# Mixture of experts: the inputs of experts 0, 1, 4 and 6 picked on TensorE by one-hot matrices, the others gathered

### What is the reference?

```python
xn = (xf - mu) / jnp.sqrt(var + 1e-05) * ln_gamma + ln_beta
logits = jnp.clip(xn @ Wr.T, -CLAMP, CLAMP)
...
top_p, top_i = jax.lax.top_k(probs, K)
...
order = jnp.argsort(experts, stable=True)
...
rank = jnp.arange(Sslots, dtype=counts.dtype) - offsets[e_s]
cap = max(1, math.ceil(math.ceil(T * K * CF) / E))
kept = rank < cap
pos = jnp.where(kept, rank, cap)
buf = jnp.zeros((E, cap, D), x.dtype).at[e_s, pos].set(xn[t_s], mode='drop')
gu = jnp.einsum('ecd,efd->ecf', buf, W12)
g, u = (gu[..., :D_FF], gu[..., D_FF:])
h = jax.nn.silu(g) * u
y = jnp.einsum('ecf,edf->ecd', h, W3)
y_slot = y[e_s, jnp.minimum(pos, cap - 1)] * (w_s * kept.astype(x.dtype))[:, None]
out = jnp.zeros((T, D), x.dtype).at[t_s].add(y_slot)
...
x = x + jnp.tanh(g_ffn[1]) * out
```

### What was edited?

For experts 0, 1, 4 and 6 TensorE picks the rows: z is kept in SBUF in a high and a low part (`zhl`), VectorE (for expert 0 partly GpSimd) makes eight one-hot tiles of an expert, and 16 products of 320 columns or less give the turned rows. `reach(i)` cuts the tiles that cannot reach every slot. Only experts 2, 3, 5 and 7 are gathered: six gathers before the first add, then two after each of the first three experts' adds. The slot lists are made within expert 0's first product, with the one-hots as moving operand, then copied and turned. Weights are split by chunk, and waited for by chunk.

```diff
+TURN = (2, 3, 4, 5, 0, 1, 6, 7)
+POOL_OH = (0, 1)
+PICKS = (0, 1, 4, 6)
+GATHERS = tuple(e for e in range(NE) if e not in PICKS)
+FETCHES = (6, 2, 2, 2, 0, 0, 0, 0, 0)
...
+def reach(i):
+    return min(CAP, (i + 1) * P)
...
 # GpSimd
+            pool.wait_ge(place_ready, 1)
+            for i in POOL_OH:
+                n = reach(i)
+                pool.tensor_scalar(picks[:, i, 0:n], slot_no[:, 0:n], place_e[:, i, 0:1], None, ALU.is_equal)\
+                    .then_inc(pick_pool, 1)
...
             pool.wait_ge(rows_out, 16 * NB)
-            for e in range(XG + 1):
-                gather(e)
+            pool.wait_ge(rows_known, 1)
+            for n in range(FETCHES[0]):
+                fetch(*fetches[n])
             pool.wait_ge(out_init, 16 * NB)
             for e in range(NE):
                 scatter(e)
-                if e + XG + 1 < NE:
-                    gather(e + XG + 1)
+                done = sum(FETCHES[:e + 1])
+                for n in range(done, done + FETCHES[e + 1]):
+                    fetch(*fetches[n])
...
 # ScalarE: after zT of each batch
+                    act.activation(zhl[:, 0, tiles, :], z["n"][:, tiles, :], ACT.Copy).then_inc(zh_ready, 1)
...
 # TensorE
+            keep_clock(5, 2)
             pe.wait_ge(mask_ready, 1)
...
             ins.then_inc(rank_psum, 1)
+            keep_clock(2, 2)
+            def pick(e):
...
+                for j, i in enumerate(TURN):
...
+                    n = reach(i)
+                    pe.matmul(bank[6][:, 0:n], zhl[:, 0, i, :], picks[:, i, 0:n], start=(j == 0), stop=False)
+                    pe.matmul(bank[6][:, 0:n], zhl[:, 1, i, :], picks[:, i, 0:n], start=False, stop=(j == NT - 1))\
+                        .then_inc(picked, 1)
+            def slots():
...
+                for j, (k, i) in enumerate(order):
+                    n = reach(i)
+                    ins = pe.matmul(SLOTS[0:3 * NE, 0:n], vals[:, k, i, :, :].rearrange("p e v -> p (e v)"),
+                                    onehot[:, k, i, 0:n], start=(j == 0), stop=(j == len(order) - 1))
+                ins.then_inc(slots_sum, 1)
...
             def up(e):
                 for c in range(NF):
                     n = NF * e + c
-                    if c == 2 and e < NE - 1:
-                        turn_rows(e + 1)
-                        if e:
+                    if e == 0 and c == 2:
+                        slots()
+                    if e == 0 and c == 3:
+                        turn_slots()
+                    if c == 2 and 1 <= e < NE - 1:
+                        pick(e + 1) if e + 1 in PICKS else turn_rows(e + 1)
+                        if e > 1:
                             down(e - 1, [0])
+                    if e >= 2:
+                        pe.wait_ge(wl_ready, NF * (e - 2) + c + 1)
...
-            keep_clock(6, 2)
-            turn_rows(0)
+            pick(0)
             for e in range(NE - 1):
                 up(e)
-                if e:
+                if e == 0:
+                    pick(1)
+                    down(0, range(NC))
+                if e > 1:
                     down(e - 1, [1, 2])
...
 # VectorE
+            pick_tiles(0, range(NT))
...
+            dve.wait_ge(pos_ready, 1)
+            slot_tiles(range(TOPK * NT - POOL_HOT))
             split_xgT(0)
             for e in range(NE):
                 for c in range(NF):
+                    if e == 0 and c:
+                        pick_tiles(1, (range(0, 3), range(3, 6), range(6, NT))[c - 1])
+                    if e == 0 and c == 2:
+                        take_slots()
+                    if e and e + 1 in PICKS and c < 2:
+                        pick_tiles(e + 1, range(NT // 2 * c, NT // 2 * (c + 1)))
                     dve.wait_ge(silu_e, n + 1)
```

More of the change, by code:

```diff
@@ L39 @@
 NF = FF // P
-WP = 2 * FF // NF
 TOPK = 2
@@ L45 @@
 POOL_HOT = 2
+TURN = (2, 3, 4, 5, 0, 1, 6, 7)
[3 more added lines that the diff above has]
+FETCHES = (6, 2, 2, 2, 0, 0, 0, 0, 0)
 POOL_N = NB - 2
 WR = 3
-XG = 4
 EPS = 1e-5
@@ L92, in build @@
         x0 = sb("x0", [P, NT, P])
-        keys = sb("keys", [P, NB * NJ, P])
-        keysT = sb("keysT", [P, NB, KEYS])
         sm = sb("sm", [P, N_SMALL])
@@ L140, in build @@
         he = room[:, 0:2 * NF * CAP].rearrange("p (n c s) -> p n c s", n=2, c=NF)
-        xg = room[:, 2560:2560 + XG * 384].rearrange("p (n c d) -> p n c d", n=XG, c=3)
+        xg = room[:, 2560:2560 + len(GATHERS) * 384].rearrange("p (n c d) -> p n c d", n=len(GATHERS), c=3)
         ye = x1[:, 0:6, :].rearrange("p (n c) d -> p n c d", n=2)
@@ L211, in build @@
         mask16 = rt("mask16", NT, NE, dt=F16)
+        place_e = rt("place_e", NT, NE)
+        slot_vals = sb("slot_vals", [3 * NE, CAP])
         vals = rt("vals", TOPK, NT, NE, 3, dt=F16)
@@ L225, in build @@
         whl32, xhl32 = whl[:, :, :, :].bitcast(F32), xhl[:, :, :, :].bitcast(F32)
+        with nc.sbuf_tensor("keys", [P, NB * NJ, P], F32) as keys, nc.sbuf_tensor("keysT", [P, NB, KEYS], F32) as keysT:
+            pass
+        picks = sb("picks", [P, NT, CAP], F32R)
+        zhl = sb("zhl", [P, 2, NT, P], F32R)
+        zh32 = zhl[:, 0, :, :].bitcast(F32)
         xgT = sb("xgT", [P, CAP])
@@ L232, in build @@
                              "keysT_in", "wqv_in"))
-        w12_in = [sem(f"w12_in{e}") for e in range(NE)]
+        w12_in = [sem(f"w12_in{n}") for n in range(WR)]
         w3_in = [sem(f"w3_in{e}") for e in range(NE)]
@@ L268, in build @@
         out_init, rows_out = sem("out_init"), sem("rows_out")
[L269 to L273, removed]
+        rows_known, xgT_psum = sem("rows_known"), sem("xgT_psum")
+        gathered = [sem(f"gathered{n}") for n in range(len(GATHERS))]
+        zh_ready, zl_pool, zl_ready, place_ready, pick_ready, pick_pool, picked = (
+            sem(n) for n in ("zh_ready", "zl_pool", "zl_ready", "place_ready", "pick_ready", "pick_pool", "picked"))
+        pos_ready, tokens_ready, onehot_ready, onehot_pool, slots_sum, slots_row, slots_psum, slots_ready = (
+            sem(n) for n in ("pos_ready", "tokens_ready", "onehot_ready", "onehot_pool", "slots_sum", "slots_row",
+                             "slots_psum", "slots_ready"))
+        xgT_ready, gu_e, silu_e, h_e, y_psum, y_ready = (
+            sem(n) for n in ("xgT_ready", "gu_e", "silu_e", "h_e", "y_psum", "y_ready"))
         added = sem("added")
@@ L287, in build, with slot_col, pair @@
         HQ_ORDER = (1, 0, 2, 3, 4, 5)
-        SLOT_BANK = (7, 5, 4)
+        SLOTS = bank[7]
+        def slot_col(c):
+            return SLOTS[0:SC[c][1], CAP + 3 * NE * c:CAP + 3 * NE * (c + 1)]
+        def pair(w, c):
+            return w.rearrange("p (u f) -> p u f", u=2)[:, :, c * P:(c + 1) * P]
+        def reach(i):
+            return min(CAP, (i + 1) * P)
         Y_BANK = {NE - 3: (5, 7, 0), NE - 1: (5, 6, 7)}
@@ L329, in load_w12 @@
                     sp.wait_ge(wl_pool, n + 1) if n < 2 else sp.wait_ge(wl_ready, NF * (n - 1))
-                sp.dma_start(w12[:, e % WR, :], w12_T[:, e, :]).then_inc(w12_in[e], 16)
+                sp.dma_start(w12[:, e % WR, :], w12_T[:, e, :]).then_inc(w12_in[e % WR], 16)
             for e in range(NE):
@@ L397, in _ @@
             for e in range(2):
-                pool.wait_ge(w12_in[e], 16)
+                pool.wait_ge(w12_in[e % WR], 16)
                 pool.tensor_scalar(whl[:, e, 0, :], w12[:, e, :], 1.0, 0.0, ALU.mult, ALU.add).then_inc(wh_pool, 1)
@@ L427, in _ @@
                     pool_normalise("n", b - 1, x3)
+            for b in range(POOL_N):
+                tiles = slice(b * TPB, (b + 1) * TPB)
+                pool.wait_ge(zh_ready, b + 1)
+                pool.tensor_tensor(zhl[:, 1, tiles, :], z["n"][:, tiles, :], zh32[:, tiles, :], ALU.subtract)\
+                    .then_inc(zl_pool, 1)
             pool.wait_ge(c16_in_s, 16)
@@ L434, in _, with fetch @@
                                chosen[:, :, :, :].rearrange("p k i e -> p k (i e)"), ALU.mult).then_inc(tokens_ready, 1)
+            pool.wait_ge(place_ready, 1)
[3 more added lines that the diff above has]
+                    .then_inc(pick_pool, 1)
             pool.wait_ge(pos_ready, 1)
             for i in range(NT - POOL_HOT, NT):
[L438 to L450, removed]
+                n = reach(i)
+                pool.tensor_scalar(onehot[:, TOPK - 1, i, 0:n], slot_no[:, 0:n], pos[:, TOPK - 1, i:i + 1], None,
+                                   ALU.is_equal).then_inc(onehot_pool, 1)
+            def fetch(e, c):
+                n, m = GATHERS.index(e), SC[c][1]
+                pool.indirect_dma_start(xg[0:m, n, c, :], None, z_rows,
+                                        bass.IndirectOffsetOnAxis(ap=idx_g[0:m, c, e:e + 1], axis=0))\
+                    .then_inc(gathered[n], 16)
             def scatter(e):
@@ L462, in scatter @@
                                             compute_op=ALU.add).then_inc(added, 16)
+            fetches = [(e, c) for e in GATHERS for c in range(NC)]
```

(117 more changed lines are left out.)

### What does the profiler show before the change?

The page is one execution under the profiler, slowest core; times in us unless marked ns, Lnnn a source line. Parts: engine busy times, 40 slices in busy tenths (PEclk is TensorE's granted clock), DMA queues, the critical chain, the costliest instruction groups (busy, mean ns, idle before and its releaser), DMA issues.

```text
span 213.5 us, 2953 instructions
## 1 busy us (share of the span) xinstructions
PE 156.4 (73%) x944; PEld 125.8 (59%) x944; DVE 118.0 (55%) x409; ACT 90.1 (42%) x222; POOL 99.8 (47%) x112
## 2 busy tenths in 40 slices
PE   0389958869456978999952986999999969956000
PEld 0156746746334647878831755899899958855000
DVE  4666896568889985567759601465446544020000
ACT  5708535368231265455232002567756855032000
POOL 1170892229133111042203277756788875765580
PEclk9999997999999699999996557999999999969655
DMA  5999800003300000001120011114543221312210
GB/s 135 302 270 370 330 11 0 2 0 98 101 0 3 0 0 0 3 25 49 51 77 0 0 27 46 45 38 113 135 75 91 20 36 12 27 13 18 24 12 0
DMA packets 13422, 13.65 MB, mean 64 GB/s; under 512 B 2132, under 2 KB 10848, under 8 KB 13280
## 3 DMA queue, kind: packets, MB, share of 16 engines
q1 hardware_dynamic: 9696, 11.21, 16.8%
q0 software_dynamic: 3712, 2.27, 8.0%
HBM read 11.47 MB, written 2.36 MB: 65 GB/s over the span
## 4 chain that ended last, share of the span: by engine, by line
PE 41%; DVE 23%; issue 10%; DMA 10%; POOL 7%; ACT 4%; SPq 1%; POOLq 0%; DVEq 0%; ACTq 0%
PE bank L999 7%; PE bank L713 5%; DMA out<-x,idx_s 5%; POOL out L460 5%; PE bank L679 5%; PE bank L988 4%; PE bank L993 3%; DMA keys<-ctx_keys 3%; PE bank L989 3%; PE bank L918 3%; PE bank L752 2%; DVE gsum L1159 2%; PE bank L956 2%; PE bank L968 2%; DVE h L1203 1%
## 5 line engine op out<-in xcount | busy, mean ns | idle before, releaser
L460 POOL DMA_INDIRECT out<-x,idx_s x24 | 36.8, 1535 | 17.4 <-ACT x L645 8.5
L1463 DVE TENSOR_TENSOR room<-bank,silu 128x320 f32<-128x320 f32 x32 | 15.6, 491 | 29.4 <-ACT silu L658 28.7
L448 POOL DMA_INDIRECT room<-z_rows,idx_g x24 | 23.3, 972 | 11.9 <-issue 6.7
L999 PE MATMUL bank<-w,room 128*128 128x128 f32 (+1 forms) x192 | 25.3, 280 | 0.0
L988 PE MATMUL bank<-xhl,whl 128*128 128x320 f32 x64 | 22.0, 351 | 3.5 <-DVE room L1463 2.7
L999 PEld LDWEIGHTS bank<-w,room 128*128 128x128 f32 (+1 forms) x192 | 22.4, 173 | 1.5 <-issue 0.2
L989 PE MATMUL bank<-xhl,whl 128*128 128x320 f32 x64 | 20.5, 327 | 0.0
L685 PE MATMUL bank<-c 128*128 128x256 f32 x72 | 20.2, 426 | 0.0
L658 ACT ACTIVATE silu<-bank 128x320 f32<-128x320 f32 x32 | 13.9, 437 | 13.8 <-PE bank L993 11.7
L685 PEld LDWEIGHTS bank<-c 128*128 128x128 f32 x72 | 14.8, 214 | 2.5
L988 PEld LDWEIGHTS bank<-xhl,whl 128*128 128x128 f32 x64 | 12.9, 201 | 5.2 <-DVE room L1463 2.7
(11 more groups left out here) (232 smaller groups left out, 337.7 us busy)
## 6 DMA issues: line engine op xcount, KB each, us to landing
w<-w_T SPq DMA_DIRECT2D x8, 512.0 KB, 3.7
w<-w_T SPq DMA_DIRECT2D x8, 256.0 KB, 10.2
keysT<-ctx_T SPq DMA_DIRECT2D x1, 1024.0 KB, 7.9
keys<-ctx_keys SPq DMA_DIRECT2D x1, 768.0 KB, 6.9
out<-x_wt SPq DMA_DIRECT2D x4, 128.0 KB, 1.9
z_rows<-z_a SPq DMA_DIRECT2D x4, 128.0 KB, 1.8
x<-x SPq DMA_DIRECT2D x1, 384.0 KB, 4.2
room<-z_rows,idx_g POOLq DMA_INDIRECT x24, 2.7
```

The lines of the kernel that those rows point to most:

```text
L448: pool.indirect_dma_start(xg[0:m, e % XG, c, :], None, z_rows, bass.IndirectOffsetOnAxis(ap=idx_g[0:m, c, e:e + 1], axis=0))\
L460: pool.indirect_dma_start(out_rows, bass.IndirectOffsetOnAxis(ap=idx_s[0:m, c, e:e + 1], axis=0), ye[0:m, e % 2, c, :], None, bounds_check ...
L999: ins = pe.matmul(y_out(e, k), he[:, e % 2, c, s:s + m], w3[:, e, c, :], start=(c == 0), stop=(c == NF - 1))
L1463: dve.tensor_tensor(he[:, e % 2, c, :], bank[2 * (n % 2) + 1][:, 0:CAP], silu[:, n % 2, :], ALU.mult)\
```

### What were the times without the change?

| what | value |
| --- | --- |
| median of 3 runs | 216.04 us (215.46 to 219.55) |
| the profiled execution, its own time | 215.28 us |
| its span in the profile | 213.5 us |
| busy: PE, DVE, ACT, POOL | 156.4, 118.0, 90.1, 99.8 us |
| chain that ended last: PE, DVE, issue, DMA, POOL, ACT | 41%, 23%, 10%, 10%, 7%, 4% |
| mean granted TensorE clock | 0.90 |

### What was expected?

Bound: the chain of adds on GpSimd from the first add. Span 213.5 - 3.8 (fewer gathers in rounds) - 7.0 (earlier first add) + 1.5 (late y) = 204.2, plus 2 us above the span: 206.4 us, range 201.5 to 211.5.

### Did it help?

Change in run time: -3.8%.

| | before | after |
| --- | --- | --- |
| median | 216.39 us (215.46 to 219.55, 4 runs) | 207.88 us (207.27 to 208.24, 4 runs) |
| profiled execution, its time and span | 215.28, 213.5 us | 207.27, 205.5 us |
| mean granted TensorE clock | 0.90 | 0.96 |

The ratio is 0.9617, with a 95% interval of 0.957 to 0.966: faster by 3.8%. Ratios and intervals here leave out slow executions, those more than 1.5% above the fastest of the same kernel, such as the one of 219.55 us. The prediction was 206.4 us (201.5 to 211.5).

What follows compares the result with a forecast made beforehand.

Steps and rivals of the forecast that it cites:

- The adds on GpSimd are the chain, and TensorE has slack.: From the first add, at 145.30, to the span's end at 213.5, GpSimd's adds set the pace and hold TensorE back.
- The slot lists come later, indices near 129.5 and first gather near 130.4.: Ahead of the gathers: indices move from 122.34 to near 129.5, the first gather from 123.42 to near 130.4.
- Expert 0's first product waits for its low part behind the 14 slot tiles, until near 124.: Expert 0's input comes near 119.5; VectorE's slot tiles (4.0 us) delay its low part, so the product completes near 124.
- The first add comes at 138.3, 7.0 us earlier.: After the first gather near 130.4, six gathers take 7.6 us; y of expert 0 is there near 136.5.
- The three rounds with gathers take 8.1 us instead of 9.4, 3.8 off, and late y of experts 1 and 2 costs 1.5.: Rounds after the first add: each of three loses one gather, about 1.26 us; TensorE's later y gives back 1.5 us.
- The five rounds behind them keep 39.9 us.: Rounds without gathers, taken as unchanged: four take 29.2 us, 7.3 each, and the last takes 10.7.
- the 204.2 forecast: Predicted span, in us: 213.5 - 3.8 - 7.0 + 1.5.
- The other side, 217 us, if later slot lists kept the first add at 145 and TensorE the rounds at 9.4,: VectorE's extra one-hots and later lists hold expert 0; middle rounds stay at 9.4 us: 217 us; no chance of its own.

### Why was the prediction right, and where its sum was off?

The kernel took 207.88 us (median of 4) against 216.39 before, ratio 0.9617 (0.957 to 0.966); forecast were 206.4 us. **The main cause, shown:** GpSimd issues 12 gathers instead of 24 between the slot lists and the end, and expert 0's rows y, which its first add needs, are there before the first add's turn comes in GpSimd's queue. From the first gather to the end of the span the traces show 90.1 us before and 75.5 after, 14.6 less, of which 6.6 are given back because the slot lists are ready later (first gather at 130.03 instead of 123.42): 8.0 us of span.

Of the two, the number of gathers carries most. With all 12 gathers ahead of the first add, y of expert 0 lay ready for 9.6 us, no less than it came earlier than before (9.2), so its early start had no part, and the kernel still took 0.971 of the time before, against 0.962 with six ahead; the traces put six ahead at 0.7 us, and the times leave room for up to 4. Neither a shorter batch ahead nor an early expert 0 helps by itself. With one expert less gathered ahead in the old kernel, and its gathers moved into the rounds, the time rose to 219.0 us against 215.3, as the first add waited 6.9 us for y of expert 0 and stayed at 146. With expert 0 alone picked and twelve gathers ahead (21 in all), y of expert 0 was ready 10.4 us before the first add, and the kernel was no faster than before (ratio 1.006). With expert 0 alone picked and six gathers ahead it took 266.6 us, since each expert's y waited for gathers that stood behind the adds of the expert before; with nine ahead it took 214.1 (one run). In the changed kernel six ahead are experts 2 and 3, and the gathers that stand behind expert 0's and 1's adds are needed two rounds later or more, as experts 1, 4 and 6 need none. The margin is about 1 us: with TensorE relieved of 8.2 us of work it waited 2.0 us for one of these gathers.

TensorE's mean granted clock rose from 0.90 to 0.96. The kernel with expert 0 alone picked and twelve gathers ahead has the same new filler products, and was no faster, so they do not carry the gain by themselves. How much of the gain is the clock's was not measured: no run has the old fillers with the new gathers.

Point by point:

- *The adds on GpSimd are the chain, and TensorE has slack.* Right. With the third product of experts 1 to 7 left out, 8.2 us of TensorE's work, the ratio to the kernel before was 0.960 against 0.962 with it, and the stretch from the first add to the end fell by only 1.7 us. The profile's chain gives PE half of the span after the change; that comes from one wait for several semaphores, put down to ScalarE, where the landing of the adds came at the same moment.
- *The slot lists come later, indices near 129.5 and first gather near 130.4.* Measured 128.95 and 130.03.
- *Expert 0's first product waits for its low part behind the 14 slot tiles, until near 124.* Right in kind: TensorE waited 2.4 us for it, and it completed at 122.75.
- *The first add comes at 138.3, 7.0 us earlier.* Measured 137.76, 7.5 earlier. (130.4 and 7.6 us for six gathers, the terms of this step, make 138.0.) Nine gathers less ahead are worth 11.3 us (1.26 each) and the wait for y of expert 0 that has gone 2.9; 6.6 are lost to the later lists.
- *The three rounds with gathers take 8.1 us instead of 9.4, 3.8 off, and late y of experts 1 and 2 costs 1.5.* This is the term that was mis-sized. A round is the time from one expert's first add to the next expert's. These three took 10.2, 8.8 and 8.2 us, 27.2 in sum against 28.3 before: 1.1 off instead of 2.3 net. GpSimd stood idle for y of expert 1 for 1.6 us beyond its usual 0.3, for that of expert 2 for 0.4: 2.0 instead of 1.5. Without these waits the rounds would have taken 8.6, 8.4 and 8.2, 3.1 off instead of 3.8. In the first round y of expert 1, scaled from 146.71 on, held the add until 147.96; with TensorE relieved that round took 8.5.
- *The five rounds behind them keep 39.9 us.* They took 40.5 (7.7, 7.3, 8.8, 7.1, 9.7). One took 8.8, as the last add ahead of it took 4.3 us to land; in this trace the adds took from 2.5 to 4.5 us to land, half of them 3.2 or less.

The errors of the last two points, less the half microsecond that the first add came early, are the 1.3 us by which the span, 205.5, lies above the 204.2 forecast. From there the forecast adds 2 us for what the time lies above the span and gives 206.4, where the sum is 206.2; in the profiled execution it was 1.8.

*The other side, 217 us, if later slot lists kept the first add at 145 and TensorE the rounds at 9.4,* did not come: y of expert 0 was being scaled at 134.77, 9.2 us earlier than before (143.96), although VectorE's share of the span rose from 55% to 62%. The two rows of ScalarE, before and after:

```profile
143.96 0.87 ACT L645 ACTIVATE x<-bank,ws 128x128 f32<-128x128 f32 x3 [1.17 <-PE bank L999]
...
134.77 0.87 ACT L683 ACTIVATE x<-bank,ws 128x128 f32<-128x128 f32 x3 [1.74 <-PE bank L1074]
```

The Trainium skill (DMA: Bandwidth & Descriptors, Rules for kernel authors) says that an accumulating DMA must wait for the semaphore of an earlier DMA on the same bytes, as a write that lands in between is lost. That is why an expert's adds wait here; what the wait is worth is in the trace, 1.9 to 2.5 us of idle GpSimd per expert where no gather fills it, and 3.6 once.

### What carries over to other kernels?

When one queue issues both the gathers that feed a loop and the adds that end it, count its instructions from the first to the end: here 12 fewer were worth most of 14.6 us, and where six of them stood was worth 0.7 us by two traces (2 us by the times, give or take 2). Before shortening the batch ahead of the first add, draw the ring add, gather, turn, y, add: with a lead of one expert too few a round went from 9.5 to 20 us. Relieving another engine can bring the ring back, as it did for 2.0 us here. A gate released by the later of two things, here the gathers and y of expert 0, pays only when both move, so price both before crediting either.

### What was not expected of the hardware?

- Six gathers moved from the rounds to the queue ahead cost 0.7 us in sum (one trace each). A gather in a round had been put at about 0.5 us, as it fills GpSimd's wait for adds to land (1.9 us idle without one). Six more ahead of the adds take 7.5 us (7.7 to 15.3), and the stretch behind fell by 6.8 us in sum (67.7 to 60.9). Set side by side, the rounds of the two traces split the 6.8: 2.0 us are y of experts 1 and 2, late with six ahead and early with twelve; 3.3 are the two gathers in each of three rounds, 0.9 to 1.25 us a round beyond the wait that they fill; 1.5 lie in the later rounds, 1.2 of them in the one whose last add took 4.3 us to land. So a gather in a round was worth about 0.55 us, against 1.26 ahead.
- A pick of 320 rows by 16 products took TensorE 2.2 us (129.49 to 131.71) and VectorE 2.5 us of one-hots; three gathers take GpSimd 3.8 us, and a gather lands 2.5 to 3.8 us after issue. The Trainium skill (GPSIMD Engine Reference, When to use GPSIMD) lists gather and scatter with data-dependent indexing among the work for which GPSIMD is the only option; for a gather of rows that are in SBUF this kernel's trace differs, as TensorE does it by one-hot products, and for the scatter into HBM no run here has another way.
- The granted clock: in the old kernel TensorE was idle for 3.4 us behind the logits (until 114.86), and its clock was 0.64 of full speed from 112 to 118 and 0.50, the 1.2 GHz level, from 118 to 124. With five filler products in that gap (ten matmul instructions) and two more at 114.44 it was 1.00 from 110 to 120 and fell to 0.77 only from 120 to 125, where TensorE waited 2.4 us for the low part.
